# Cutting the inner layer of a gated feed-forward network into a shared tail of 42 and five pieces of 128

### What does this kernel compute?

```python
HID = int(256 * 4 * 2 / 3)          # 682
h = shift_token(x)
h = (h - mu) / jnp.sqrt(var + 1e-05) * lg + lb
h = h @ w1 + b1                      # 256 -> 2 * 682
a, g = jnp.split(h, 2, axis=-1)
h = a * jax.nn.gelu(g, approximate=False)
x = x + h @ w2 + b2                  # 682 -> 256
```

### What was edited?

The inner layer is cut into a tail of 42 (the features from 640 on) that comes first as piece 0, and five pieces of 128. For the tail, the 42 columns of the value half and the 42 of the gate half stand in one 128-column group of w1, the gate's at an offset of 64, so that one set of six products gives both in one bank. The tail's low part is written into partitions 64 to 105 of the tile of its high part, over a second copy of w2's tail rows, so that high x high and high x low are one product over 106 rows; partitions 32 to 63 are cleared by GpSimd at the start of every stage. The downward products run over pieces 0 to 4 for both output halves, and then over the last piece for both.

```diff
-PIECE = [HID // NC + (c < HID % NC) for c in range(NC)]
-PIECE_AT = [sum(PIECE[:c]) for c in range(NC)]
-W1C = PIECE_AT[-1] + HID + P
+FULL = P * (NC - 1)
+TAIL = HID - FULL
+PIECE = [TAIL] + [P] * (NC - 1)
+PIECE_AT = [FULL] + [P * c for c in range(NC - 1)]
+TG = 64
+W1C = 2 * FULL + P
...
             def mlp_weights(l):
-                sp.dma_start(w1_sb[:, :, 0:2 * HID], w1[l].rearrange("(k p) n -> p k n", p=P)).then_inc(mlp_w, 16)
+                w1r = w1[l].rearrange("(k p) n -> p k n", p=P)
+                for s in range(2):
+                    sp.dma_start(w1_sb[:, :, s * FULL:(s + 1) * FULL], w1r[:, :, s * HID:s * HID + FULL]).then_inc(mlp_w, 16)
+                    sp.dma_start(w1_sb[:, :, 2 * FULL + s * TG:2 * FULL + s * TG + TAIL],
+                                 w1r[:, :, s * HID + FULL:(s + 1) * HID]).then_inc(mlp_w, 16)
...
+                    sp.dma_start(w2_sb[TG:TG + TAIL, 0, :], w2[l, FULL:HID, :]).then_inc(w2_in, 16)
...
-                    for s in (1, 0):
-                        a = s * HID + PIECE_AT[c]
+                    for s in (1, 0) if c else (0,):
+                        a = s * FULL + PIECE_AT[c] if c else 2 * FULL
...
-                    for ch in range(KD):
-                        if not first:
+                    for c, ch in [(c, ch) for cs in (range(NC - 1), (NC - 1,)) for ch in range(KD) for c in cs]:
+                        z = PIECE[c]
+                        if c == 0 and not first:
                             pe.wait_ge(y_added, W(2, n - 1, ch + 1))
-                        for c in range(NC):
-                            z = PIECE[c]
-                            if ch == 0:
-                                pe.wait_ge(ag_low, W(NC, n, c + 1))
+                        if ch == 0:
+                            pe.wait_ge(ag_low, W(NC, n, c + 1))
+                        cs = slice(ch * P, (ch + 1) * P)
+                        if c == 0:
+
+                            mm(banks[:, 6 + ch, :], w2_hi[0:TG + z, c, cs], AG_hi[0:TG + z, c, :], start=True, stop=False)
+                            mm(banks[:, 6 + ch, :], w2_lo[0:z, c, cs], AG_hi[0:z, c, :], start=False, stop=False)
+                        else:
                             for i, (w, h) in enumerate(((w2_hi, AG_hi), (w2_hi, AG_lo), (w2_lo, AG_hi))):
-                                last = mm(banks[:, 6 + ch, :], w[0:z, c, ch * P:(ch + 1) * P], h[0:z, c, :],
-                                          start=(c == 0 and i == 0), stop=(c == NC - 1 and i == 2))
-                        last.then_inc(w2_ready, 1)
+                                last = mm(banks[:, 6 + ch, :], w[:, c, cs], h[:, c - (h is AG_lo), :], start=False,
+                                          stop=(c == NC - 1 and i == 2))
+                        if c == NC - 1:
+                            last.then_inc(w2_ready, 1)
...
-                    act.wait_ge(g_ready, W(NC, n, c + 1))
+                    if c:
+                        act.wait_ge(g_ready, W(NC - 1, n, c))
+                    else:
+                        act.wait_ge(a_ready, W(NC, n, 1))
...
-                    nc.scalar.activation(G[0:z, c % 2, :], banks[0:z, 4 + c % 2, :], ACT.Gelu,
-                                         bias=b1_sb[0:z, 1, c:c + 1]).then_inc(gelu_done, 1)
+                    o, bank = (0, 4 + c % 2) if c else (TG, 2)
+                    nc.scalar.activation(G[0:z, c % 2, :], banks[o:o + z, bank, :], ACT.Gelu,
+                                         bias=b1_sb[o:o + z, 1, c:c + 1]).then_inc(gelu_done, 1)
...
-                act.wait_ge(w2_in, (p + 1) * 16 * NC)
+                act.wait_ge(tail_zero, p + 1)
+                act.wait_ge(w2_in, (p + 1) * 16 * (NC + 1))
                 for c in range(NC):
                     nc.scalar.activation(w2_hi[0:PIECE[c], c, :], w2_sb[0:PIECE[c], c, :], ACT.Copy).then_inc(w2_high, 1)
+                nc.scalar.activation(w2_hi[TG:TG + TAIL, 0, :], w2_sb[TG:TG + TAIL, 0, :], ACT.Copy).then_inc(w2_high, 1)
...
-                    tt(AG_lo[0:z, c, :], AG[0:z, c % 2, :], AG_hi[0:z, c, :].bitcast(F32), ALU.subtract).then_inc(ag_low, 1)
+                    out = AG_lo[:, c - 1, :] if c else AG_hi[TG:TG + z, c, :]
+                    tt(out, AG[0:z, c % 2, :], AG_hi[0:z, c, :].bitcast(F32), ALU.subtract).then_inc(ag_low, 1)
...
+                nc.gpsimd.memset(w2_hi[32:TG, 0, :].bitcast(F32), 0.0)
+                nc.gpsimd.memset(AG_hi[32:TG, 0, :].bitcast(F32), 0.0).then_inc(tail_zero, 1)
+                wait_alone(pool, tail_zero, p + 1)
```

More of the change, by code:

```diff
@@ L100, in macaron @@
         SPACE = 35300
-        SHARED_BY_LAYER = 11300
+        SHARED_BY_LAYER = 11360
         OWN_LOCAL = 16400
@@ L178, in macaron, with parts_of @@
         RS4 = mlp.take(4)
-        def parts_of(name, cols):
-            return [ctx.enter_context(nc.sbuf_tensor(f"{name}_{part}", [P, cols], F32R)) for part in ("hi", "lo")]
+        def parts_of(name, cols, cols_lo=None):
+            return [ctx.enter_context(nc.sbuf_tensor(f"{name}_{part}", [P, n], F32R))
+                    for part, n in (("hi", cols), ("lo", cols_lo or cols))]
         w1_hi, w1_lo = (z.rearrange("p (k n) -> p k n", k=KD) for z in parts_of("w1", KD * W1C))
@@ L185, in macaron @@
         HN_hi, HN_lo = parts_of("hn", 2 * KD * BLK)
-        AG_hi, AG_lo = (z.rearrange("p (c n) -> p c n", c=NC) for z in parts_of("ag", NC * BLK))
+        AG_hi, AG_lo = (z.rearrange("p (c n) -> p c n", n=BLK) for z in parts_of("ag", NC * BLK, (NC - 1) * BLK))
         cau = Cut(arena)
@@ L300, in macaron @@
         w2_low = sem("w2_low")
+        tail_zero = sem("tail_zero")
         m_hn_lo = sem("m_hn_lo")
@@ L566, in mlp_weights @@
                     for s in range(2):
-                        sp.dma_start(b1_sb[0:z, s, c:c + 1], b1[l:l + 1, s * HID + a:s * HID + a + z].rearrange("o p -> p o"))\
+                        o = TG if s and c == 0 else 0
+                        sp.dma_start(b1_sb[o:o + z, s, c:c + 1], b1[l:l + 1, s * HID + a:s * HID + a + z].rearrange("o p -> p o"))\
                             .then_inc(mlp_w, 16)
@@ L886, in step @@
                     down(n, first)
-                pe.wait_ge(mlp_w, (p + 1) * 16 * (1 + 2 * NC + 6))
+                pe.wait_ge(mlp_w, (p + 1) * 16 * (4 + 2 * NC + 6))
                 mean(0, True)
@@ L1201, in step @@
                     high(n, NC - 1, first)
-                act.wait_ge(mlp_w, (p + 1) * 16 * (1 + 2 * NC + 6))
+                act.wait_ge(mlp_w, (p + 1) * 16 * (4 + 2 * NC + 6))
                 nc.scalar.activation(w1_hi, w1_sb, ACT.Copy).then_inc(w1_high, 1)
                 square(0)
-                act.wait_ge(w2_in, (p + 1) * 16 * NC)
+                act.wait_ge(tail_zero, p + 1)
+                act.wait_ge(w2_in, (p + 1) * 16 * (NC + 1))
                 for c in range(NC):
                     nc.scalar.activation(w2_hi[0:PIECE[c], c, :], w2_sb[0:PIECE[c], c, :], ACT.Copy).then_inc(w2_high, 1)
+                nc.scalar.activation(w2_hi[TG:TG + TAIL, 0, :], w2_sb[TG:TG + TAIL, 0, :], ACT.Copy).then_inc(w2_high, 1)
                 affine(0, True)
@@ L1510, in step @@
                     add(n)
-                dve.wait_ge(mlp_w, (p + 1) * 16 * (1 + 2 * NC + 6))
+                dve.wait_ge(mlp_w, (p + 1) * 16 * (4 + 2 * NC + 6))
                 dev(0)
@@ L1517, in mlp_phase @@
                 hn0(0, True)
-                dve.wait_ge(w2_high, (p + 1) * NC)
+                dve.wait_ge(w2_high, (p + 1) * (NC + 1))
                 for c in range(NC):
@@ L1741, in layers @@
             def layers(n, half):
-                nc.gpsimd.memset(w1_sb[:, :, 2 * HID:W1C], 0.0).then_inc(setup, 1)
+                for s in range(2):
+                    last = nc.gpsimd.memset(w1_sb[:, :, 2 * FULL + s * TG + TAIL:2 * FULL + (s + 1) * TG], 0.0)
+                last.then_inc(setup, 1)
                 with pool.Fori(0, DEPTH) as l:
```

### Where does the old version spend its time?

The page is one execution under the profiler, slowest core; times in us unless marked ns, Lnnn a source line. Parts: engine busy times, 40 slices in busy tenths (PEclk is TensorE's granted clock), DMA queues, the critical chain, the costliest instruction groups (busy, mean ns, idle before and its releaser), DMA issues. The chain is left out here.

```text
span 4700.9 us, 82733 instructions
## 1 busy us (share of the span) xinstructions
PE 4045.9 (86%) x26976; PEld 2826.4 (60%) x26976; DVE 3018.4 (64%) x6604; ACT 2315.9 (49%) x4677; POOL 1255.1 (27%) x1019
## 2 busy tenths in 40 slices
PE   5999899899989668888888888887999897999897
PEld 4888677688867433333333333336888676888676
DVE  3888644788744466775765766716888445888544
ACT  2666533566633114455455454554666433666432
POOL 2666300566500100000000000005666003666200
PEclk8999899899999858999999999998999998999998
DMA  3000100000000100000000000010000100000002
GB/s 126 1 0 0 43 0 6 8 0 0 0 6 0 39 2 2 2 3 3 3 3 3 3 3 3 2 74 13 0 0 0 44 0 13 1 0 0 7 0 72
DMA packets 39182, 56.80 MB, mean 12 GB/s; under 512 B 16904, under 2 KB 31920, under 8 KB 38192
## 3 DMA queue, kind: packets, MB, share of 16 engines
q1 hardware_dynamic: 38960, 53.99, 3.3%
HBM read 39.81 MB, written 12.59 MB: 11 GB/s over the span
## 5 line engine op out<-in xcount | busy, mean ns | idle before, releaser
L648 PE MATMUL banks<-arena 128*32 128x512 f32 (+14 forms) x5504 | 1127.5, 465 | 178.2 <-DVE arena L1597 109.5
L1597 DVE TENSOR_REDUCE arena<-banks 128x1 f32<-128x512 f32 (+3 forms) x1280 | 721.4, 606 | 205.1 <-PE banks L648 190.6
L648 PEld LDWEIGHTS banks<-arena 128*32 128x32 f32 (+3 forms) x5504 | 351.5, 111 | 826.4 <-DVE arena L1597 470.2
L1270 ACT ACTIVATE arena<-banks 128x1024 f32<-128x1024 f32 (+3 forms) x640 | 561.0, 895 | 470.1 <-PE banks L648 465.5
L1139 ACT ACTIVATE local_space<-local_space 128x256 f32<-128x256 f32 x1024 | 506.1, 496 | 399.1 <-DVE local_space L1420 399.1
L648 PE MATMUL banks<-local_space 64*128 64x256 f32 (+1 forms) x6144 | 505.6, 316 | 3.5 <-DVE local_space L1391 3.5
L1710 POOL TENSOR_TENSOR local_space<-local_space 128x1024 f32<-128x1024 f32 x128 | 301.5, 2356 | 626.2 <-DVE local_space L1368 626.2
L648 PEld LDWEIGHTS banks<-local_space 64*128 64x128 f32 (+1 forms) x6144 | 413.4, 155 | 65.3 <-issue 47.4
L1712 POOL TENSOR_TENSOR local_space<-local_space,half_neg 128x16 f32<-128x16 f32 x128 | 374.4, 2925 | 23.1 <-DVE local_space L1401 23.1
L1476 DVE SCALAR_TENSOR_TENSOR mlp_space<-banks,layer_space,mlp_space 114x512 f32<-114x512 f32 (+1 forms) x192 | 144.2, 751 | 361.9 <-PE banks L648 205.8
L1779 POOL COPY arena<-XA 128x512 f32 (+1 forms) x32 | 34.4, 1075 | 1271.1 <-DVE arena L1576 1249.5
(11 more groups left out here) (143 smaller groups left out, 7399.6 us busy)
## 6 DMA issues: line engine op xcount, KB each, us to landing
resid<-XB SPq DMA_DIRECT2D x2, 4098.0 KB, 12.4
layer_space<-in_tables SPq DMA_DIRECT2D x4, 2048.0 KB, 15.9
layer_space<-in_L_ffn_wqkv SPq DMA_DIRECT2D x4, 1536.0 KB, 13.9
XB<-resid SPq DMA_DIRECT2D x12, 512.0 KB, 7.3
layer_space<-in_L_ffn_w SPq DMA_DIRECT2D x4, 1364.0 KB
arena<-in_L_attn_x SPq DMA_DIRECT2D x8, 512.0 KB, 4.9
out<-arena SPq DMA_DIRECT2D x8, 512.0 KB, 3.0
XB<-resid SPq DMA_DIRECT2D x4, 513.0 KB, 5.7
```

What stands on the lines that cost most here:

```text
L648: return nc.tensor.matmul(*a, **k)
L1270: nc.scalar.activation(PR[:, t % 2, 2 * hp:2 * hp + 2, 0:w], banks[:, 2 * hp:2 * hp + 2, 0:w], ACT.Exp, scale=CSCALE).then_inc(e_done, 1)
L1597: nc.vector.reduce_max(MXP[:, r * HG + h, kc:kc + 1], banks[:, 4 + i % 2, 0:w], AX.X).then_inc(s1_max, 1)
```

### How fast was the old version?

| | |
|---|---|
| time, median of 3 runs | 4700.57 us (4700.11 to 4701.63) |
| the profiled execution | 4702.72 us, span 4700.9 us |
| TensorE busy (matmul) | 4045.9 us, 86% of the span |
| VectorE busy | 3018.4 us, 64% |
| ScalarE busy | 2315.9 us, 49% |
| GpSimd busy | 1255.1 us, 27% |
| mean granted TensorE clock | 0.949 |

### What happened to the run time?

Run time went down by 1.5%.

The kernel after the change takes 4628.6 us (median of 4 runs, 4622.3 to 4631.5), against 4700.8 us before (4700.1 to 4701.6): a ratio of 0.9845, 95% interval 0.983 to 0.9861. That is 72 us, where 48 had been forecast, and outside the range of 4640 to 4668.

A forecast was written before the change was run, and what follows sets the result against it. The prediction took TensorE to bound the feed-forward stage. From 4700.6 us it took 51.5 us for products saved and added 4.3 us for longer stage starts: 4653 us, range 4640 to 4668.

The forecast's parts named there:

- the load of w2: Start of each of four stages: one more transfer and cast lengthen the chain by about 1.1 us, 4 us in all.
- Products leave at one step each: Feed-forward stage, TensorE: each 512-column product costs its issue step, taken as 0.23 us.
- The gain per block: Feed-forward blocks: eight products fewer, of which seven count at 0.23 us each, 51.5 us over 32 blocks.
- The downward products were to save one step a block: Downward products fall from 36 to 34 per block; the first half's removed one only lengthens a wait, so one counts.
- The wait for the fifth piece's low part: Downward products, after the twelfth: PE's 0.5 us wait stays, and the first half's removed tail product only lengthens it.
- The last piece's products last: Downward products: the sixth piece's low part came directly behind the fifth's, so moving its products last gains little more.
- The way in which it might have been slower: Every block: shorter first piece makes PE wait over 1.6 us more; at 1.9 us about 4714 us; chance of slower 0.03.
- The tail's gate: Upward products: it should be done before the third piece wants its bank, as the next block's variance products lie between.

### Why was the prediction wrong in size?

**The main causes of the gain.** The kernel gives back 72 us, and two things make nearly all of it. The first is six upward products less in every block: making them again in the kernel after raises the time of a block by 1.36 us, 43.5 us over 32 blocks. The second is the load of w2 at the start of each of the four stages, which now comes in pieces of 128 and 42 rows instead of 114 and 113. With w2 loaded in transfers of 128, 112 and 1 rows and nothing else changed, the kernel before takes 4677.7 us instead of 4701.8, 24 us less. With two transfers of 113 rows put back, the starts of the four stages of the kernel after are 20 us longer.

**The step that failed, and the main cause of the miss: the load of w2.** The prediction put the load down as a chain with one transfer and one cast more, each at its old mean, and booked 4.3 us as a loss. It should have been a gain of about 25 us, so this term alone is off by 29 us; the whole forecast was off by 24. The 11.53 us for which the casts of w2 waited before were taken as they stood and got no term of their own, though all of w2 is only 0.7 MB. In the second stage nothing else was being moved, and the rate there was 133 GB/s for the pieces of 114 rows and 24 to 25 GB/s for those of 113. The rate row of that stretch was in the trace of the kernel before, and the prediction did not use it. The Trainium skill, DMA: Bandwidth & Descriptors, section "Why a DMA increments its semaphore by 16 and not by 1", says that such a transfer is spread over the largest number of engines, 16 at most, that divides the size of its outer dimension, which for a load of rows into partitions is their count. By that rule 114 rows go to 6 engines, 113 to 1, 42 to 14 and 128 to 16, and the trace agrees: 133 and 25 GB/s before, up to 274 GB/s after.

**Products leave at one step each: right.** TensorE is the bound of the blocks. Six upward products made again raised the block period from 28.17 to 29.53 us, 0.227 us for each, against the 0.23 used.

**The gain per block: right in sum (1.61 us forecast, 1.62 measured), by luck: two errors of about 0.4 us cancel.**

- The downward products were to save one step a block, and they cost 0.18 us more than before (9.14 against 8.96 us). The product over 42 rows stands between products over 106 and 128 rows, and the steps around it are 0.32, 0.43 and 0.33 us. With that product widened to 106 rows these steps are 0.23 us, the downward products take 8.73 to 8.76 us, which is the one step less that was forecast, the period is 27.76 us and the kernel takes 4616.0 us. So some 12 us of the gain are still lost to the narrow product. The weight loads of the 42-row product and of the one behind it started only with their products, where the load of the 106-row weights ran under the product before. The Trainium skill, TensorEngine Tiling (Array Packing), section "Key Properties", says that changing the tiling mode drains TensorE. The trace agrees in so far as the extra time comes and goes with the row count, though the rows do not show the mode itself.
- The upward products stepped at 0.234 us before and step at 0.228 after, in the mean over the first stage; over 66 products that is 0.4 us. The prediction had one price for both kernels. With w1's columns shifted by 12 bytes the kernel after steps at 0.232 us, so the place of the weight slices in memory makes about two thirds of the difference. Slices of 114 columns began at varying addresses, those of 128 all begin at multiples of 512 bytes from the row's start. The shift raised the period by only 0.14 us, about 4.5 us over 32 blocks, because the later arrival at the downward products shortened the wait there by 0.10 us. The other third has no cause shown, and aligned slices in the kernel before were not run.

**The wait for the fifth piece's low part: right.** It stayed, with 0.68 us between two starts instead of 0.73. The forecast named the affine work that holds ScalarE, and the upward products of the last pieces. The rows show the first of the two: the fifth piece's GELU starts right behind the affine work, and the product that waits starts 3.64 us later in both kernels. Six more products made at the start of the block left the wait at 0.68 us. Time saved between that GELU and the wait is mostly lost: of 0.39 us saved with the 106-row product 0.24 went into it, so that it grew to 0.92 us.

**The last piece's products last: right.** The old order costs 0.1 us a block, 3 us in all by the period.

**The way in which it might have been slower, TensorE outrunning ScalarE and VectorE by over 1.6 us more a block, did not come about.** The tail's gate is done while the variance products run, and no new wait appears between the upward products.

**What stays open.** The block periods and stage starts add up to 52 + 25 = 77 us, and the measured gain is 72 us. The causal attention between the second and the third stage, which the change does not touch, took 1594.9 us before and 1601.6 us after in the two profiled executions, from the first load of XB ahead of it to the store of XB behind it. In the profiled executions of the six experiments it took between 1594.6 and 1603.9 us, in no order that fits their edits. It goes roughly with the granted clock of TensorE: averaged over this stretch that was 0.919 before and 0.916 after, 0.921 where the stretch took 1594.6 us and 0.914 where it took 1603.9. The difference is of the size that is missing; what lowered the clock stays open. Other stretches that the change does not touch vary too: the first load of w2 was issued at 559.70 us before and at 556.86 after.

### What carries over to other kernels?

Give a transfer into partitions a row count with many divisors, best a multiple of 16, even if some rows are not needed. A wait for a small load is a reason to look at its rate before its fixed costs are believed. When a matrix is cut anew, recount three things beside the number of products: the shape of every transfer, the row count of neighbouring products, and the address at which the weight slices start. Between the start of another engine's chain and the wait for its result, a saved product is worth little until that chain moves; one saved ahead of the chain is worth its full step.

### What did the runs show of the hardware?

- Transfers of 113 rows of 1 KB ran at 24 to 25 GB/s, those of 114 at about 133 GB/s, and those of 128 and 42 together at up to 274 GB/s, all issued from the same queue.
- A 42-row product between products of 106 and 128 rows stretched three steps from 0.23 to 0.32, 0.43 and 0.33 us, by 0.4 us in sum. Between 113 and 114 rows, and between 106 and 128, there was no such loss.
- Moving fp32r weight slices by 12 bytes, from places that were multiples of 512 bytes from the start of their row, raised the mean step of a 512-column product from 0.228 to 0.232 us, at a granted clock of 1.00 in both kernels.
